# Eleven more products of zeros on TensorE between the second piece of the adjacency and the first masks

## The chip, the cores and the metric

The kernel runs on the eight NeuronCores of one Trainium2 chip. Every core runs the same program on its own eight graphs of the 64, and the cores exchange nothing. A time is the device time of one execution in microseconds (us), and it is that of the slowest core. The profiler records one execution, core by core; the "span" of a core is the time from its first to its last instruction.

## The reference

For each of 64 graphs, `x` is 128 nodes by 128 channels and `adj` a 128 by 128 matrix of integers, of which the values 1 to 4 name relations. Cut to what matters:

```python
def reference(x, adj, ...):
    x = x + gnn(layernorm(x), adj, weight, bias)
    x = x + ffn(layernorm(x), ln_w, ln_b, W, b)

def gnn(x, relation, weight, bias):
    masks = (relation[None] == rel_ids[:, None, None, None])   # four relations
    h = einsum('rbnm,bmd->rbnd', masks, x)
    return einsum('rbnd,rdo->bno', h, weight) + bias

def ffn(x, ...):                                               # 30 steps, one after the other
    h = h + 0.01 * tanh(h)
    h = h * sigmoid(h)
    h = layernorm(h, ln_w, ln_b)
    h = einsum('bsc,dc->bsd', h, W) + b
```

## The kernel before, in words

A core works on its eight graphs in four pairs ("duos", j = 0 to 3), and the duos in two waves (duos 0 and 1, then 2 and 3). There is no scheduler: each engine has its program written out by hand, and semaphores join the programs.

**Loads.** SyncE's queue loads `x_in` in three pieces (duo 0, duo 1, duos 2 and 3), and then the weights. ScalarE's queue loads the adjacency `adj_in` in the same three pieces, each with a semaphore of its own (`adj_loaded[0]` to `adj_loaded[2]`). ScalarE casts the first two pieces to `adj_b` (L329), GpSimd (POOL) the third (L282).

**The first layer, before the loop.** VectorE (DVE) takes statistics of `x_in` (L397), forms the inverse root of the variance by a scan in three steps (L415, L422, L426), compares the adjacency with 1 to 4 to make `mask` (L465), and makes the normalized `x` in two half-precision parts: the "high" part (L452), and the "low" part (L459), which is the rest against the normalized `xn` of ScalarE (L337). TensorE's function `gather` (L592) multiplies a part with the masks of a graph, 128 by 512 elements to an accumulation bank; ScalarE copies the sum to `h_sb` (L343); TensorE's function `weigh` (L604) multiplies it with the four relation weights; DVE adds the result to `x` (L495), takes statistics, and makes the first `H` of the loop (L505).

**TensorE's order there** is that of its program: first `warm_up(WARM_AT_START)`, eleven products of a zero tile with itself (L610), which only wait for the zeros and whose result nobody reads; then the eight gathers of wave 0, `weigh` of graphs 0 to 2, two gathers of graphs 4 and 5 ("the second gathers"), `weigh` of graph 3, the other gathers of wave 1, and the rest of `weigh`. A further `warm_up` of ten products stands at the first step of the loop. A product of float32 operands shows in the profile as two matmul records and two weight loads, so eleven products are 22 records.

```python
pe.wait_ge(zeros_ready, 1)
warm_up(WARM_AT_START)
for j in (0, 1):
    for c in range(PARTS):
        for e in range(DUO):
            gather(j * DUO + e, c)
for g in (0, 1, 2):
    weigh(g)
gather(4, 0)
gather(5, 0)
weigh(3)
```

A first gather of wave 0 waits for the high part of its duo and for all four masks of the wave, which need the casts of both first pieces of the adjacency. The second gathers wait for the high part of duo 2.

**The loop.** Then come 30 steps of tanh, SiLU, transpose, statistics, product and scaling on all engines.

Of the kernel before, what the change touches and what calls it, by code (L numbers as in the profile page):

```python
# [89 lines left out]


WARM_AT_START = 11
WARM_BEFORE_STEPS = 10


# [10 lines left out]
def build(nc, x, adj_t, gw, vectors, fw, out):  # L106
    ctx = ExitStack()
    with ctx:
# [6 lines left out]
        def sems(name, n):  # L115
            return [sem(f"{name}{i}") for i in range(n)]
# [68 lines left out]
        def result_ps(g):  # L185

            j, e = divmod(g, DUO)
            return beside_ps[j] if e == 1 else mm_ps[j][:, 0]
# [7 lines left out]
        adj_loaded = sems("adj_loaded", 3)  # L196
# [48 lines left out]
        @block.sync  # L245
        def _(sp):
            load(sp, x_in, x, (0, 1), x_loaded[0])
            load(sp, x_in, x, (1, 2), x_loaded[1])
            load(sp, x_in, x, (2, 4), x_loaded[2])
            sp.dma_start(gw_sb[:], gw).then_inc(gw_loaded, 16)  # L250
            sp.dma_start(rows[:], vectors.rearrange("(a k) c -> a k c", a=1).to_broadcast([P, 4, P])).then_inc(
                weights_loaded, 16)
            sp.dma_start(fw_sb[:], fw).then_inc(weights_loaded, 16)
            for w in range(WAVES):
                for j in range(w * PER_WAVE, (w + 1) * PER_WAVE):
                    sp.wait_ge(o_ready[j], 1)
                for g in BY_ACT:
                    if g // WAVE == w:
                        sp.wait_ge(biased[g], STEPS)
                sp.dma_start(out[:, w * WAVE:(w + 1) * WAVE, :].rearrange("p (j g) c -> p j g c", g=DUO),  # L260
                             o_sb[:, w * PER_WAVE:(w + 1) * PER_WAVE]).then_inc(stored, 16)
            sp.wait_ge(stored, 16 * WAVES)
# [319 lines left out]
        @block.tensor  # L582
        def _(pe):
            def gather(g, c):

                j, e = divmod(g, DUO)
                pe.wait_ge((hi_ready, lo_ready)[c][j], 1)
                if c == 0:
                    pe.wait_ge(mask_ready[j // PER_WAVE], R)
                    if g >= H_BANKS:  # L590
                        pe.wait_ge(h_copied, g - H_BANKS + 1)
                done = nc.tensor.matmul(h_ps[g % H_BANKS], part[:, c, j, e], mask[:, g].rearrange("p r n -> p (r n)"),  # L592
                                        start=(c == 0), stop=(c == PARTS - 1))
                if c == PARTS - 1:
                    done.then_inc(h_summed, 1)

            def weigh(g):

                j, e = divmod(g, DUO)
                pe.wait_ge(h_copied, g + 1)  # L600
                if g == 0:
                    pe.wait_ge(gw_loaded, 16)
                for r in range(R):
                    last = nc.tensor.matmul(y_ps[j][:, e], h_sb[:, g, r], gw_sb[:, r], start=(r == 0),  # L604
                                            stop=(r == R - 1))
                last.then_inc(y_summed, 1)

            def warm_up(n):
                for _ in range(n):
                    nc.tensor.matmul(warm_ps, zeros[:], zeros[:], start=True, stop=True)  # L610

            pe.wait_ge(zeros_ready, 1)
            warm_up(WARM_AT_START)


            for j in (0, 1):
                for c in range(PARTS):
# [7 lines that stand above are left out]
            gather(4, 1)  # L625
            gather(5, 1)
            for c in range(PARTS):
                gather(6, c)
                gather(7, c)
            weigh(4)  # L630
            weigh(5)

            pe.wait_ge(w_cent_ready, 1)
            pe.wait_ge(ident_ready, 1)
            nc.tensor.transpose(wt_ps, w_cent[:], ident[:])
            nc.tensor.transpose(bt_ps, b_sum[:].to_broadcast([P, P]), ident[:]).then_inc(w_turned, 1)
            weigh(6)
            weigh(7)

            pe.wait_ge(w_eff_ready, 1)  # L640
            pe.wait_ge(b_raw_ready, 1)

            def h_plus_tanh(i, j):

                pe.wait_ge(h_ready[j], i + 1)
                if i > 0:
                    pe.wait_ge(gt_ready[j], i)
                nc.tensor.matmul(u_ps[j], ident[:], H[:, j], start=True, stop=False)  # L648
                if i == 0 and j == 0:
                    warm_up(WARM_BEFORE_STEPS)  # L650
                pe.wait_ge(tanh_ready[j], i + 1)
                nc.tensor.matmul(u_ps[j], ident[:], T[:, j], start=False, stop=True).then_inc(sum_ready[j], 1)  # L652

            def turn(i, j):
                pe.wait_ge(silu_ready[j], i + 1)
                for e in range(DUO):
                    last = nc.tensor.transpose(gt_ps[j][:, e], G[:, j, e], ident[:])  # L657
                last.then_inc(turned[j], 1)

            def product(i, g):  # L660
                j, e = divmod(g, DUO)
                pe.wait_ge(gt_ready[j], i + 1)
                nc.tensor.matmul(result_ps(g), g_t[:, j, e], w_eff[:], start=True, stop=True).then_inc(product_ready[g], 1)  # L663

            for i in range(STEPS):
                for j in SUM_BY_PE:
                    h_plus_tanh(i, j)
                for j in range(DUOS):
                    turn(i, j)
                for g in PRODUCTS:  # L670
                    product(i, g)
# [36 lines left out]
```

## Time and profile before

| what | us |
|---|---|
| median of three runs (lowest, highest) | 172.93 (172.67, 174.46) |
| the profiled execution: its own time | 171.13 |
| the profiled execution: span of the slowest core, core 2 | 169.3 |
| spans of the eight cores | 166.5 to 169.3 |

The profile's engines are PE (TensorE matmul), PEld (TensorE weight load), DVE, ACT (ScalarE), POOL (GpSimd) and SP (SyncE). "PEclk" is the granted clock of TensorE as a share of its upper level (2.4 GHz), so 0.50 is the lower level of 1.2 GHz. In the profiled execution 171.13 us of time stand beside a span of 169.3 us, so 1.83 us lie around the span. Matmuls are pipelined: the sum of single durations is longer than the stretch that they take, so a stretch is read from the start of its first record and its length.

### The profile page before, as it was taken

The page shows a single profiled execution, that of the slowest core. Times are in us where ns is not written, and L with a number is a line of the kernel's source. Part 1 is how long each engine was busy: PE and PEld are TensorE (multiplying, and loading weights), DVE is VectorE, ACT ScalarE, POOL GpSimd, SP SyncE. Part 2 cuts the span into 40 slices and gives each one's busy share as a digit, 9 for nine tenths or more (in the row PEclk, how much of TensorE's full clock was granted, in tenths as well). Part 3 has the DMA queues.
Part 4 walks back from the last instruction along what each step waited for, and adds up shares of the span by engine and source line. Part 5 has one row for each costly group of instructions (what it writes and reads, how often), then busy time and mean ns, then how long its engine had stood idle before and what let it go on. Part 6 is the DMA issues. An engine that isn't in the chain of part 4 may idle for free.

```text
span 169.3 us, 3736 instructions; the slowest of 8 cores (166.5 to 169.3 us)
## 1 busy us (share of the span) xinstructions
PE 161.3 (95%) x1084; PEld 139.9 (83%) x1084; DVE 153.8 (91%) x601; ACT 140.2 (83%) x441; POOL 37.2 (22%) x101
## 2 busy tenths in 40 slices
PE   7469999999999999999999999999999999999992
PEld 7329897878888988888888888888888888988882
DVE  1399879999999999999999999999999999999993
ACT  4066518989999999999999999999999999999991
POOL 4074060122222221112222222111222222221112
PEclk9999999999999999999999999999999999999999
DMA  5910000000000000000000000000000000000003
GB/s 100 252 36 0 6 0 0 2 2 4 0 2 0 4 0 0 2 6 0 0 0 4 2 2 0 0 4 0 0 2 4 2 0 0 0 6 0 0 0 124
DMA packets 1603, 2.38 MB, mean 14 GB/s; under 512 B 176, under 2 KB 816, under 8 KB 1584
## 3 DMA queue, kind: packets, MB, share of 16 engines
q1 hardware_dynamic: 1152, 1.64, 3.8%
q10 hardware_dynamic: 432, 0.52, 1.1%
q8 instruction: 8, 0.13, 0.3%
q14 instruction: 11, 0.09, 0.2%
HBM read 1.64 MB, written 0.52 MB: 13 GB/s over the span
## 4 chain that ended last, share of the span: by engine, by line
DVE 46%; ACT 29%; issue 11%; PE 8%; DMA 3%; ACTq 0%; DVEq 0%; SPq 0%
DVE st L397 26%; ACT T L362 19%; DVE root L426 9%; ACT V L379 5%; ACT G L367 5%; PE ps L604 4%; DVE factors L415 4%; DMA x_in<-in_x 3%; PE ps L592 3%; DVE factors L422 3%; DVE H L556 2%; DVE H L505 1%; DVE part L452 1%; DVE o_sb L556 1%; ACTq L378 0%
## 5 line engine op out<-in xcount | busy, mean ns | idle before, releaser
L663 PE MATMUL ps<-w_eff,g_t 128*128 128x128 f32 x480 | 64.4, 287 | 0.0
L663 PEld LDWEIGHTS ps<-w_eff,g_t 128*128 128x128 f32 x480 | 59.0, 190 | 1.9
L556 DVE SCALAR_TENSOR_TENSOR H<-ps,root,b_row 128x128 f32<-128x128 f32 x174 | 50.3, 345 | 0.8
L308 POOL TENSOR_TENSOR H<-V,b_row 128x128 f32<-128x128 f32 x58 | 26.4, 455 | 111.1 <-ACT V L379 111.0
L397 DVE BATCH_NORM_STATS2 st<-G 128x6 f32<-128x256 f32 x120 | 45.3, 423 | 4.2 <-ACT G L367 0.3
L362 ACT ACTIVATE T<-H 128x256 f32<-128x256 f32 x120 | 43.2, 408 | 4.1 <-DVE H L505 3.5
L652 PE MATMUL ps<-T,ident 128*128 128x256 f32 x120 | 37.6, 395 | 0.0
L648 PE MATMUL ps<-H,ident 128*128 128x256 f32 x120 | 35.9, 381 | 0.1
L371 ACT COPY g_t<-ps 128x256 f32<-128x256 f32 x120 | 35.9, 396 | 0.0
L657 PE MATMUL ps<-ident,G 128*128 128x128 f32 x240 | 32.3, 277 | 0.0
L657 PEld LDWEIGHTS ps<-ident,G 128*128 128x128 f32 x240 | 27.6, 140 | 4.7
L379 ACT ACTIVATE V<-ps,root 128x128 f32<-128x128 f32 x60 | 22.0, 367 | 10.3 <-DVE root L426 8.8
L652 PEld LDWEIGHTS ps<-T,ident 128*128 128x128 f32 x120 | 20.2, 189 | 7.6 <-ACT T L362 6.2
L540 DVE TENSOR_TENSOR U<-H,T 128x256 f32<-128x256 f32 x60 | 22.6, 417 | 0.1
L367 ACT ACTIVATE G<-ps 128x256 f32<-128x256 f32 x60 | 22.4, 374 | 0.0
L648 PEld LDWEIGHTS ps<-H,ident 128*128 128x128 f32 x120 | 18.5, 190 | 4.0 <-DVE H L505 0.5
L367 ACT ACTIVATE G<-U 128x256 f32<-128x256 f32 x60 | 21.3, 404 | 0.0
L426 DVE TENSOR_TENSOR_SCAN root<-factors,coefs 128x64 f32<-128x64 f32 x64 | 18.5, 290 | 0.0
L415 DVE TENSOR_SCALAR factors<-st 128x16 f32<-128x16 f32 x64 | 11.6, 181 | 0.2
L422 DVE TENSOR_SCALAR factors<-factors 128x40 int32<-128x40 int32 x64 | 10.8, 168 | 0.0
L592 PE MATMUL ps<-mask,part 128*128 128x512 f16 x16 | 5.6, 502 | 3.7 <-DVE mask L465 3.7
L604 PEld LDWEIGHTS ps<-gw_sb,h_sb 128*128 128x128 f32 x64 | 8.2, 201 | 0.7 <-issue 0.3
(46 smaller groups left out, 65.2 us busy)
## 6 DMA issues: line engine op xcount, KB each, us to landing
out<-o_sb SPq DMA_DIRECT2D x2, 256.0 KB, 2.2
adj_in<-in_adj ACTq DMA_DIRECT2D x2, 128.0 KB, 4.4
x_in<-in_x SPq DMA_DIRECT2D x2, 128.0 KB, 4.2
x_in<-in_x SPq DMA_DIRECT2D x1, 256.0 KB, 6.7
adj_in<-in_adj ACTq DMA_DIRECT2D x1, 256.0 KB, 6.8
gw_sb<-in_L_gnn_weight SPq DMA_DIRECT2D x1, 256.0 KB, 6.8
rows<-in_vectors SPq DMA_DIRECT2D x1, 256.0 KB, 6.9
fw_sb<-in_L_ffn_W SPq DMA_DIRECT2D x1, 64.0 KB, 6.8
```

Of the source, the lines that this page charges most:

```text
L308: nc.gpsimd.tensor_tensor((o_sb if final else H)[:, j, e], V[:, j, e], x1b[:, j, e] if final else b_row[:], ALU.add).then_inc(biased[g], 1)
L362: nc.scalar.activation(T[:, j], H[:, j], ACT.Tanh, scale=1.0 / HSCALE).then_inc(tanh_ready[j], 1)
L367: nc.scalar.activation(G[:, j], source, ACT.Silu, scale=1.0 / HSCALE).then_inc(silu_ready[j], 1)
L371: nc.scalar.copy(g_t[:, j], gt_ps[j]).then_inc(gt_ready[j], 1)
L379: nc.scalar.activation(V[:, j, e], result_ps(g), ACT.Copy, scale=root_of(g)).then_inc(scaled[g], 1)
L397: nc.vector.bn_stats(st[:, j], src[:, j].rearrange("p g c -> p c g")).then_inc(stats_ready[j // PER_WAVE], 1)
L426: nc.vector.tensor_tensor_scan(root[:, w], factors[:, w], coefs[:, factor_of(n)], 0.0, ALU.mult, ALU.add).then_inc(root_op[w], 1)
L556: done = stt(out=(o_sb if final else H)[:, j, e], in0=result_ps(g), scalar=root_of(g), in1=x1b[:, j, e] if final else b_row[:], op0=ALU.mu ...
L648: nc.tensor.matmul(u_ps[j], ident[:], H[:, j], start=True, stop=False)
L652: nc.tensor.matmul(u_ps[j], ident[:], T[:, j], start=False, stop=True).then_inc(sum_ready[j], 1)
L657: last = nc.tensor.transpose(gt_ps[j][:, e], G[:, j, e], ident[:])
L663: nc.tensor.matmul(result_ps(g), g_t[:, j, e], w_eff[:], start=True, stop=True).then_inc(product_ready[g], 1)
```

## The change

TensorE gets one more wait and eleven more products of zeros, between the products of zeros at the start and the first gather. The wait is for the second piece of the adjacency. Nothing else is changed; later lines of the kernel move down by one (from L93 on) or by four (from L616 on).

```diff
 WARM_AT_START = 11
+WARM_AFTER_LOAD = 11
 WARM_BEFORE_STEPS = 10
...
             pe.wait_ge(zeros_ready, 1)
             warm_up(WARM_AT_START)
 
+            pe.wait_ge(adj_loaded[1], 16)
+            warm_up(WARM_AFTER_LOAD)
+
 
             for j in (0, 1):
                 for c in range(PARTS):
```

On TensorE, at the start of its program, the order before was this (`ps<-zeros` is a product of zeros, `ps<-mask,part` a gather, `ps<-gw_sb,h_sb` a product of `weigh`):

```order
L610 MATMUL ps<-zeros 128x128 [waits zeros_ready]
L610 MATMUL ps<-zeros 128x128 x10
L592 MATMUL ps<-mask,part 128x512 [waits mask_ready0,hi_ready0] x2
L592 MATMUL ps<-mask,part 128x512 [waits lo_ready0] x2
L592 MATMUL ps<-mask,part 128x512 [waits mask_ready0,hi_ready1] x2
L592 MATMUL ps<-mask,part 128x512 [waits lo_ready1] x2
L604 MATMUL ps<-gw_sb,h_sb 128x128 [waits gw_loaded,h_copied]
```

At the same place of TensorE's program it is now this, with the same names:

```order
L611 MATMUL ps<-zeros 128x128 [waits zeros_ready]
L611 MATMUL ps<-zeros 128x128 x10
L611 MATMUL ps<-zeros 128x128 [waits adj_loaded1]
L611 MATMUL ps<-zeros 128x128 x10
L593 MATMUL ps<-mask,part 128x512 [waits mask_ready0,hi_ready0] x2
L593 MATMUL ps<-mask,part 128x512 [waits lo_ready0] x2
L593 MATMUL ps<-mask,part 128x512 [waits mask_ready0,hi_ready1] x2
L593 MATMUL ps<-mask,part 128x512 [waits lo_ready1] x2
L605 MATMUL ps<-gw_sb,h_sb 128x128 [waits gw_loaded,h_copied]
```

Two rows came in ahead of the first gather; every gather and every product behind it stands in the same order as before, and the programs of the other engines are the same.

## Rows read from the trace of the kernel before

**Rows 1.** Spans and mean granted TensorE clock, four of eight cores.

```profile
core 2: 169.3 us, clock 1.000
core 3: 166.7 us, clock 0.999
core 5: 168.9 us, clock 0.977
core 6: 169.0 us, clock 1.000
```

**Rows 2.** Chain that ended last, core 2, 0 to 27 us: start, length, what.

```profile
9.84 3.57 PE ps L592 x8
13.41 3.00 PE ps L604 x24
16.41 0.43 PE ps L592 x2
...
22.92 0.43 DVE x L495
...
24.52 0.30 DVE root L426
```

**Rows 3.** Timeline, core 2: start, length, engine, line, operation, count [idle before <-releaser].

```profile
1.06 5.06 PE L610 MATMUL ps<-zeros 128*128 128x128 f32 x22 [1.06 <-DVE zeros L393]
...
7.04 0.41 ACT L329 CAST adj_b<-adj_in 128x256 f16<-128x256 int32 x1 [3.00 <-DMA adj_in<-in_adj]
...
9.84 3.57 PE L592 MATMUL ps<-mask,part 128*128 128x512 f16 x8 [3.72 <-DVE mask L465]
...
10.13 0.74 DVE L459 TENSOR_TENSOR part<-xn,part 128x256 f16<-128x256 f32 x2
...
14.80 1.10 DVE L452 TENSOR_SCALAR part<-x_in,st,root 128x128 f16<-128x128 f32 x4
...
17.84 0.42 DVE L495 TENSOR_TENSOR x<-ps,xg 128x256 f32<-128x256 f32 x1 [0.41 <-PE ps L604]
...
22.92 0.42 DVE L495 TENSOR_TENSOR x<-ps,xg 128x256 f32<-128x256 f32 x1 [0.65 <-PE ps L604]
...
23.09 2.39 PE L610 MATMUL ps<-zeros 128*128 128x128 f32 x20
```

**Rows 4.** Timeline, core 3, TensorE's first wave.

```profile
1.05 5.05 PE L610 MATMUL ps<-zeros 128*128 128x128 f32 x22 [1.05 <-DVE zeros L393]
...
7.50 0.59 PE L592 MATMUL ps<-mask,part 128*128 128x512 f16 x2 [1.39 <-DVE mask L465]
...
8.25 1.47 PE L592 MATMUL ps<-mask,part 128*128 128x512 f16 x6 [0.16 <-DVE part L459]
...
9.56 2.84 PE L604 MATMUL ps<-gw_sb,h_sb 128*128 128x128 f32 x24
```

**Rows 5.** Chain that ended last, core 3, 0 to 27 us.

```profile
12.25 1.17 DVE part L452 x2
13.42 0.05 issue
13.46 0.60 PE ps L592 x2
...
21.99 0.30 DVE root L426
```

**Rows 6.** Stretches of 1 us, core 5: PE, PEld, DVE, ACT, POOL busy (count), PEclk, DMA, GB/s.

```profile
8.00:9.00 1.00, 0.53 (x2) 0.21 (x2) 1.00 (x4) 1.00 (x4) 0.67 (x1) 0.50 0.28 92
```

**Rows 7.** Chain that ended last, core 5, 0 to 27 us.

```profile
9.52 2.74 PE ps L592 x6
12.26 3.79 PE ps L604 x24
16.05 0.43 PE ps L592 x2
...
24.16 0.30 DVE root L426
```

**Rows 8.** Timeline, core 5, DVE's high parts of wave 1.

```profile
13.72 1.10 DVE L452 TENSOR_SCALAR part<-x_in,st,root 128x128 f16<-128x128 f32 x4
```

**Rows 9.** Stretches of 1 us, core 1, around its first gathers.

```profile
7.00:8.00 1.00, 0.73 (x3) 0.32 (x4) 0.81 (x3) 0.93 (x3) 0.00 (x0) 0.95 0.94 344
8.00:9.00 1.00, 1.00 (x3) 0.30 (x2) 0.97 (x3) 0.49 (x1) 0.20 (x1) 0.50 0.86 199
```

## The prediction, made before the run

> **What bounds the kernel now.** I read the spans of the cores first, because the time is that of the slowest core. Core 2 ends last with 169.3 us; cores 5 and 6 follow with 168.9 and 169.0, and core 3 ends at 166.7 [rows 1]. The reader is to ask what makes 2.6 us of difference between cores that run the same program.
>
> The second view is the chain of waits of core 2 up to the loop [rows 2]. From 9.84 us it is TensorE alone: eight gathers (3.57 us), 24 records of weigh (3.00), then the second gathers at 16.41, and so on without a gap until DVE adds the last duo at 22.92; the scan of the roots for duos 2 and 3, the last step before their first H, starts at 24.52. From that scan to the end of the span core 2 takes 169.3 - 24.52 = 144.78 us; core 3 takes 166.7 - 21.99 = 144.71 [rows 1, 5], core 5 168.9 - 24.16 = 144.74 [rows 1, 7]. So the loop is the same on each core to 0.1 us, and all of the difference is made ahead of it.
>
> The third view is the timeline of that part. In core 3 six gathers take 1.47 us, 0.245 each [rows 4]. In core 5 six take 2.74, 0.457 each [rows 7], and there the granted clock reads 0.50, the lower of its two levels [rows 6]. Core 2's eight take 3.57, 0.446 each [rows 2], so I take them to run at the lower level too. Its mean clock reads 1.000 [rows 1], but a record of the clock can't make a product that takes twice as long a fast one; I go by the durations. What TensorE did before: its zeros ended at 6.12 in core 2 (1.06 + 5.06), and the first gather came at 9.84, after 3.72 us of idling for the masks [rows 3]; in core 3 the idling was 1.39 us [rows 4]. So a late second piece of the adjacency costs twice: work starts late, and it then runs at the lower level.
>
> **The change part by part.** It adds a wait and 22 records of zeros on TensorE, and removes and moves nothing else. Queued behind the new wait are all the gathers, and ScalarE's copies and DVE's additions wait for those.
>
> *The wait itself* costs nothing: the masks, for which the first gather waits anyway, are made from the same piece after its cast. In core 2 the cast starts at 7.04 [rows 3], which I take as the moment of landing.
>
> *The burst.* At the upper level 20 records of zeros take 2.39 us (the ten products at the loop's first step), so 22 take 2.39 x 1.1 = 2.63; at the start of core 2 the 22 took 5.06 [rows 3]. These are the two ends. At the first, the burst runs from 7.04 to 9.67 and is over 0.17 us before the first gather can start: hidden under the wait for the masks. At the second it lasts until 12.10. I take the first for the sum, because the idling before the burst is now only 7.04 - 6.12 = 0.92 us, less than the 1.39 us after which core 3 gathered at the upper level [rows 4].
>
> The Trainium skill, page "TensorE: Matmul & The Clock Gate", section "What's actually happening", speaks against counting eleven products: the lower level is the array's default, lasting work releases it, and what is issued until then runs slowly, however many products that is. By that rule a burst that finds the clock down pays its 5.06 us and ends at 12.10; by the 2.39 us row it ends at 9.67. The trace agrees with the rule so far as core 2's own first burst shows it, 22 records in 5.06 us.
>
> *The gathers and weigh of wave 0.* With the clock kept up, the first two gathers start at 9.84 as before. The other six wait for the low parts, of which DVE has the first ready halfway through 10.13 to 10.87, so at 10.50 [rows 3]. Six gathers at core 3's 1.47 us give about 12.0, and 24 records of weigh at core 3's 2.84 us [rows 4] about 14.9. Before, weigh ended at 16.41 [rows 2]. TensorE would be 1.5 us earlier.
>
> *What is late next.* The second gathers need DVE's high part of duo 2. In core 2 DVE makes four such halves from 14.80 on in 1.10 us [rows 3], so two are ready at 15.35, and with the 0.05 us of issue that core 3 shows [rows 5] the second gathers start at 15.40. TensorE's gain is cut there from 1.5 to 16.41 - 15.40 = 1.01 us, and 0.50 us of idling appears ahead of them, which also covers a burst that ends up to half a microsecond late.
>
> *From there to the scan.* Core 2 takes 24.52 - 16.41 = 8.11 us now [rows 2]. Core 3, where TensorE already waits for the high part, takes 21.99 - 13.46 = 8.53 [rows 5], as DVE's and POOL's work fall together otherwise. The changed core 2 will be in core 3's position, so I take 8.53: the scan starts at 15.40 + 8.53 = 23.93, **0.59 us earlier**. With 8.11 the gain is 1.01, the upper bound for core 2. DVE's idling before its additions, 0.41 + 0.65 = 1.06 us [rows 3], allows as much. The lower bound comes with the slower rival below.
>
> *The other cores.* Core 5 by the same steps: two high halves at 13.72 + 0.55 + 0.05 = 14.32 [rows 8], plus 8.53 gives 22.85 against 24.16, a gain of 1.31 (1.73 with 8.11). Core 3 pays: its zeros end at 6.10, the burst at 8.73, where the first gather started at 7.50. Eight gathers and 24 records behind it (1.47 x 8/6 = 1.96, and 2.84) end at 13.53, by 0.07 us later than its second gathers at 13.46; it lies 2.6 us behind the slowest core, so this price is invisible. Core 2 stays the slowest, at 169.3 - 0.59 = 168.7.
>
> **The sum.** In the profiled execution's own time 171.13 - 0.59 = 170.54 us. The median of the runs lies 1.80 us higher, at 172.93; the profile doesn't show why, and I carry the difference over: 172.93 - 0.59 = 172.34, say **172.3 us**, or 0.3% faster. About 1%, 1.73 us, is what a measurement of this kernel can tell from no change, so this reads as no change.
>
> **The rivals.**
>
> *A larger gain.* If the slowest core of most executions is one like core 5, where weigh ran at the lower level too (3.79 us against 2.84 [rows 4, 7]), and the stretch behind takes 8.11 us, the gain is 1.73 us: 171.2. For it speaks that the median lies above the profiled execution, so landings may be later there; against it, that it needs the best of both numbers.
>
> *No gain: the clock falls all the same.* In core 1 the clock still read 0.95 on average while the first gathers began, and 0.50 in the next microsecond [rows 9]: it fell while TensorE worked, after an idle stretch that was already over. If the burst only postpones such a fall into the gathers, the burst is hidden, the gathers stay at 0.45 us each, and the time stays 172.9. Against it: the burst fills 2.63 of the 3.72 us that were idle in core 2.
>
> *Slower: the burst itself runs at the lower level and holds the gathers back.* It would end at 12.10 instead of 9.84 in core 2. If the clock then is up, eight gathers and 24 records end at 12.10 + 1.96 + 2.84 = 16.90, and the scan starts at 16.90 + 8.11 = 25.01, 0.49 us late: 173.4, still within 1%. If zeros don't raise the clock at all, the whole chain moves by 12.10 - 9.84 = 2.26 us: 175.2. It decides once the burst ends more than half a microsecond after the first gather could start. For it: in core 2 all 22 zeros of the first burst stayed slow, and its gathers were slow again. Against it: core 3's first burst was just as slow (5.05 us), and its gathers, 1.39 us later, ran at the upper level [rows 4].
>
> **How the numbers follow.** The forecast, a gain of a few tenths to 1.3 us, gets 0.62; the larger gain 0.14; no gain 0.15; the slower rival 0.09, of which a little stays within 1%. So faster by over 1% has 0.14, slower by over 1% 0.08, and no change 0.78. The range goes down to the full 1.73 us off the median with a little for the runs' own spread, 171.0. Upward the runs alone reached 174.46 from 172.93, and the milder slow case stands at 173.4: I end at 174.2, which leaves out the 175.2.
>
> **What would show it right or wrong.** In the changed profile the late cores should show 22 more records of zeros in about 2.6 us, six gathers in about 1.47 us instead of 2.74, a wait of TensorE for DVE's high part ahead of the second gathers, and an unchanged 144.7 us from the scan on. A burst of about 5 us, gathers at 0.45 us each behind it, or DVE idling longer than 1.06 us ahead of its additions would make the prediction wrong; so would slowest cores whose scan doesn't move at all.

## The result, and the profile after

Over 20 runs of each kernel the median went from 172.62 us (170.31 to 174.46) to 170.87 us (170.15 to 171.80). The ratio of the compared runs is 0.9935, with a 95% interval from 0.9914 to 0.9957: the change makes the kernel faster by 0.65%, some 1.1 us. The ratio leaves out runs more than 1.5% above the fastest of their kernel, and of the kernel before six of the twenty times lie above that line (172.86 us), which is why it shows less than the medians, 1.75 us apart. The forecast was 172.93 to 172.3, or 0.34%: the right direction, and about half of the measured gain. From 172.93 the ratio gives 171.8 us, inside the stated range of 171.0 to 174.2; the median of the changed kernel's twenty runs, 170.87, lies just under its lower end.

The spans of the changed kernel's profiled execution, for the cores of [rows 1]:

```profile
core 2: 169.0 us, clock 0.987
core 3: 167.9 us, clock 1.000
core 5: 167.6 us, clock 1.000
core 6: 167.2 us, clock 0.999
```

Cores 5 and 6 are down by 1.3 and 1.8 us, core 3 is 1.2 us later, core 2 hardly moved. But pieces of the input land at other moments in each execution: in core 5 the second piece of the adjacency now landed at 4.34 us instead of 6.06. Single spans of two executions don't compare; the way from the landing (the start of the cast) to the last root scan ahead of the loop is a better measure. Core 4 of the changed kernel is a late core, with a landing at 6.35. Its timeline, to be laid beside [rows 3, 4]:

```profile
6.37 2.72 PE L611 MATMUL ps<-zeros 128*128 128x128 f32 x22 [0.86 <-DMA adj_in<-in_adj]
...
9.88 1.47 PE L593 MATMUL ps<-mask,part 128*128 128x512 f16 x6 [0.17 <-DVE part L460]
...
11.18 2.84 PE L605 MATMUL ps<-gw_sb,h_sb 128*128 128x128 f32 x24
...
14.74 0.61 PE L593 MATMUL ps<-mask,part 128*128 128x512 f16 x2 [0.71 <-DVE part L453]
```

The burst takes 2.72 us, the gathers and weigh run at core 3's old durations, and TensorE now idles 0.71 us for DVE's high part ahead of the second gathers. The chain of the same core from there, as [rows 5]:

```profile
14.74 0.61 PE ps L593 x2
...
23.21 0.30 DVE root L427
```

That is 8.47 us to the scan, and 23.21 - 6.35 = 16.86 us from the landing. Core 2 went otherwise. Its timeline, answering to [rows 3]:

```profile
7.37 0.41 ACT L330 CAST adj_b<-adj_in 128x256 f16<-128x256 int32 x1 [2.97 <-DMA adj_in<-in_adj]
7.39 4.35 PE L611 MATMUL ps<-zeros 128*128 128x128 f32 x22 [2.07 <-DMA adj_in<-in_adj]
...
11.57 1.89 PE L593 MATMUL ps<-mask,part 128*128 128x512 f16 x8
...
13.30 2.84 PE L605 MATMUL ps<-gw_sb,h_sb 128*128 128x128 f32 x24
```

One stretch of it, with the columns of [rows 6]:

```profile
8.00:9.00 1.00, 1.00 (x7) 1.00 (x7) 1.00 (x6) 0.00 (x0) 0.36 (x1) 0.50 0.33 114
```

TensorE had idled 2.07 us when the piece landed, the granted clock went to 0.50 inside the burst, and the burst took 4.35 us. It ended at 11.74, and the gathers directly behind it, with no wait of their own in the chain (compare [rows 2]):

```profile
11.74 1.73 PE ps L593 x8
13.46 2.68 PE ps L605 x24
16.14 0.43 PE ps L593 x2
...
24.25 0.30 DVE root L427
```

Even so the gathers ran fast, and the scan came 24.25 - 7.37 = 16.88 us after the landing, as in core 4. In the kernel before that way was 24.52 - 7.04 = 17.48 in core 2 and 24.16 - 6.06 = 18.10 in core 5 [rows 3, 7].

The landing of the adjacency is a good mark on late cores only. The chain of core 2 does start with it; that of core 4 starts with the second piece of `x_in`, which landed 0.20 us before the cast of the adjacency began, and those of the early cores 0, 3, 5 and 6 start with the third piece of `x_in`. From the chains of cores 2, 4 and 0, in this order (start, length):

```profile
1.17 6.17 DMA adj_in<-in_adj
...
1.18 4.97 DMA x_in<-in_x
...
1.65 8.51 DMA x_in<-in_x
```

So an early landing of the adjacency alone does not put a core ahead, as core 0 shows: its adjacency landed at 4.59, and its scan, at 23.27, is no earlier than core 4's.

Each execution lists the span and the mean granted clock of its eight cores. Taken over all executions that a comparison counts, this shows more than one profile can:

| kernel | executions | cores with a mean clock under 0.995 | median span of the slowest core, us |
|---|---|---|---|
| before (beside the first four experiments) | 29 | 132 of 232 | 170.4 |
| changed | 20 | 4 of 160 | 168.6 |

In 23 of these 29 executions of the kernel before the slowest core is one whose mean clock is 0.980 or less, as core 5 with 0.977 in [rows 1]; in the changed kernel it never is. So the slowest core's span came down by 1.8 us; where the two kernels ran side by side again, in the last two sets of experiments, by 1.5 (170.15 to 168.6, and 170.2 to 168.7). The time around that span rose from a median of 1.87 to 2.19 us and took some of it back; what that 0.3 us is, nothing here shows.

The count needs care: a low mean shows a fall that was recorded, but a mean of 1.000 does not show a fast core. The durations of the profiled executions are the safer count. In the kernel before, five of eight cores have gathers at the slow pace of about 0.45 us (cores 0, 1, 2, 5 and 6), though only three of them have a mean under 0.995. In the three profiled executions of the whole change, this one and the two below, the gathers of all 24 cores take about 0.25 us each.

### The profile page after: what moved, and what is told of

It is laid out like the page before. It is cut to its first block, busy times and chain, and to the rows that moved or that the text cites. A ratio compares the mean times of both kernels' runs of the same rounds, so it can differ in the third digit from the quotient of the medians.

```text
span 169.0 us, 3780 instructions; the slowest of 8 cores (167.2 to 169.0 us)
## 1 busy us (share of the span) xinstructions
PE 162.7 (96%) x1106; PEld 142.5 (84%) x1106; DVE 153.6 (91%) x601; ACT 140.1 (83%) x441; POOL 36.7 (22%) x101
## 4 chain that ended last, share of the span: by engine, by line
DVE 44%; ACT 29%; issue 11%; PE 9%; DMA 4%; ACTq 1%; DVEq 0%
DVE st L398 26%; ACT T L363 19%; DVE root L427 9%; ACT V L380 5%; ACT G L368 5%; PE ps L605 4%; DVE factors L416 4%; DMA adj_in<-in_adj 4%; DVE factors L423 3%; PE ps L611 3%; PE ps L593 2%; DVE H L557 2%; DVE H L506 1%; DVE o_sb L557 1%; ACTq L379 0%
## 5 line engine op out<-in xcount | busy, mean ns | idle before, releaser
L611 PE MATMUL ps<-zeros 128*128 128x128 f32 x64 | 11.0, 348 | 3.1 <-DMA adj_in<-in_adj 2.1
L611 PEld LDWEIGHTS ps<-zeros 128*128 128x128 f32 x64 | 10.6, 260 | 3.4 <-DMA adj_in<-in_adj 2.3
```

## The experiments

All edits are against the changed kernel. The theory: the burst keeps TensorE's clock at its upper level, or brings it back there, before gathers and weigh of wave 0, and that alone is the gain. The rivals are in the expectations. A measured figure without another name is the ratio to the kernel before, with its 95% interval.

**The wait alone.**

```diff
-WARM_AFTER_LOAD = 11
+WARM_AFTER_LOAD = 0
```

> Only the new wait, without the eleven products. Theory (the burst keeps or brings TensorE's clock to its upper level before the gathers of wave 0): nothing of the gain is left, ratio 1.000 within 0.3%; the cores whose second piece lands late show six gathers in about 2.74 us again, and from the landing (start of the cast) to the root scan of duos 2 and 3 they take 17.5 to 18.1 us. Rival (the wait, or another alignment of the instructions, made the gain): ratio 0.993 to 0.995, as with the whole change.

Measured: 0.9958 (0.9915 to 1.0), which decides nothing. Of the core records 41 of 72 have a mean clock under 0.995, as before the change. The profile shows where the cost sits. Core 0, landing 6.80 (the `L453` row is DVE making the high parts of wave 1):

```profile
9.62 1.01 PE L593 MATMUL ps<-mask,part 128*128 128x512 f16 x2 [4.13 <-DVE mask L466]
...
11.34 2.74 PE L593 MATMUL ps<-mask,part 128*128 128x512 f16 x6 [0.70 <-DVE part L460]
...
13.87 3.35 PE L605 MATMUL ps<-gw_sb,h_sb 128*128 128x128 f32 x24
...
14.51 1.10 DVE L453 TENSOR_SCALAR part<-x_in,st,root 128x128 f16<-128x128 f32 x4
...
17.06 0.60 PE L593 MATMUL ps<-mask,part 128*128 128x512 f16 x2
...
25.34 0.29 DVE L427 TENSOR_TENSOR_SCAN root<-factors,coefs 128x64 f32<-128x64 f32 x1
```

Core 1 of the same execution, landing 6.66:

```profile
9.37 3.32 PE L593 MATMUL ps<-mask,part 128*128 128x512 f16 x8 [3.50 <-DVE mask L466]
...
12.52 2.84 PE L605 MATMUL ps<-gw_sb,h_sb 128*128 128x128 f32 x24
...
14.33 1.10 DVE L453 TENSOR_SCALAR part<-x_in,st,root 128x128 f16<-128x128 f32 x4
...
15.20 0.59 PE L593 MATMUL ps<-mask,part 128*128 128x512 f16 x2
...
23.49 0.29 DVE L427 TENSOR_TENSOR_SCAN root<-factors,coefs 128x64 f32<-128x64 f32 x1
```

Both gather slowly. Core 0 needs 25.34 - 6.80 = 18.54 us to the scan, core 1 only 23.49 - 6.66 = 16.83, no more than with the burst. In core 1 the eight gathers came in one run and weigh was fast again (2.84 us), so that the second gathers, at 15.20, stood only 0.27 us behind the moment when DVE's high part allowed them (14.33 + 0.55 + 0.05 = 14.93); in core 0 DVE's low parts came late, so that the last six gathers, slow as well, began only at 11.34, weigh was slow too (3.35), and the second gathers were late by 17.06 - 15.11 = 1.95 us. I had expected 17.5 us or more on each core with slow gathers: that was wrong for core 1. The kernel before has such a core too: core 0, landing 6.03, took 3.63 us for eight gathers and 2.84 for weigh, and needed 16.84 us to the scan. Because the time had told nothing apart, the same kernel ran once more:

> The wait alone once more, since its first ratio, 0.9958 with an interval from 0.9915 to 1.0, told the theory and the rival not apart. Theory (the clock): 0.996 to 1.003, a share of core records with a mean clock under 0.995 of about one half as in the kernel before, and slowest cores of 170 us or more. Rival (the wait made a part of the gain): 0.995 or less.

Measured: 1.0008 (0.9969 to 1.0047), 36 of 72 core records under 0.995, a median of 170.4 us for the slowest core. Taken together, 0.9958 and 1.0008 show no gain from the wait; a share in the gain of some tenths of a percent they don't exclude.

**Twenty-two products at the start, no wait.**

```diff
-WARM_AT_START = 11
-WARM_AFTER_LOAD = 11
+WARM_AT_START = 22
+WARM_AFTER_LOAD = 0
...
-            pe.wait_ge(adj_loaded[1], 16)
```

> Twenty-two products at the start without the new wait, so the same number of zeros in one stretch. Theory: they end at 1.06 + about 7.3 = 8.4 us on every core, whatever has landed; the gathers run at the upper level (six in 1.47 us), a late core no longer finds the clock down in its burst, and the time is that of the whole change or up to 0.4 us less: ratio 0.990 to 0.995 to the kernel before. Rival (the moment matters: the burst must come right before the gathers): cores that land at 7 us or later gather slowly again, and the ratio is 0.996 or more.

Measured: 0.995 (0.9911 to 0.9989), 7 of 80 core records under 0.995. A gain is there without the wait, by its centre most of it, so the products make it; that the place behind the wait is better the times don't show. The rival holds for single cores: core 5, landing 6.62, has its zeros done at 7.63, idles 1.40 us, and its clock falls in the middle of its gathers. Its timeline:

```profile
9.03 0.59 PE L593 MATMUL ps<-mask,part 128*128 128x512 f16 x2 [1.40 <-DVE mask L466]
...
10.07 2.03 PE L593 MATMUL ps<-mask,part 128*128 128x512 f16 x6 [0.46 <-DVE part L460]
...
11.89 3.98 PE L605 MATMUL ps<-gw_sb,h_sb 128*128 128x128 f32 x24
```

Two stretches of it (PEclk is the third number from the right):

```profile
10.00:11.00 1.00, 0.93 (x4) 0.37 (x5) 1.00 (x3) 0.50 (x2) 1.00 (x2) 0.92 0.00 0
11.00:12.00 1.00, 1.00 (x4) 0.64 (x4) 0.97 (x4) 0.87 (x3) 1.00 (x3) 0.50 0.00 0
```

The first two gathers ran fast, the clock went down during the next six (2.03 us instead of 1.47), and weigh took 3.98 us instead of 2.84. This core needed 23.98 - 6.62 = 17.36 us to the scan; the other late cores, 2 and 6, 16.84 and 16.89.

**No zeros ahead of the gathers.**

```diff
-WARM_AT_START = 11
-WARM_AFTER_LOAD = 11
+WARM_AT_START = 0
+WARM_AFTER_LOAD = 0
...
-            pe.wait_ge(adj_loaded[1], 16)
```

> No products of zeros ahead of the gathers at all (those at the first step of the loop stay). Theory: every core gathers at the lower level, six in about 2.74 us, and takes 17.5 to 18.1 us or more from the landing to the root scan; the late cores are as late as before, so the ratio is 1.000 to 1.008. Rival (the clock of the gathers isn't what costs): ratio 1.000 and 16.9 us on the early cores as before.

Measured: 0.9984 (0.9952 to 1.0016): the eleven products that the kernel before makes at its start are worth nothing that can be measured. The centre is below the 1.000 to 1.008 that I gave, though not apart from it. All eight cores gather slowly (0.44 to 0.47 us each), and need 17.09 to 19.27 us from the landing to the scan; cores 0 and 1, with 17.21 and 17.09, stay under the 17.5 that I had expected. Yet none of this kernel's 88 core records has a mean clock under 0.995: the record leaves out the lower level at which the gathers ran. Core 2 and core 6 of the experiment before make a pair that differs in little but the clock. Core 2 without zeros, landing 6.16:

```profile
8.87 1.01 PE L593 MATMUL ps<-mask,part 128*128 128x512 f16 x2 [8.87 <-DVE mask L466]
...
10.68 2.74 PE L593 MATMUL ps<-mask,part 128*128 128x512 f16 x6 [0.80 <-DVE part L460]
...
13.21 4.08 PE L605 MATMUL ps<-gw_sb,h_sb 128*128 128x128 f32 x24
...
17.14 0.60 PE L593 MATMUL ps<-mask,part 128*128 128x512 f16 x2
...
25.43 0.29 DVE L427 TENSOR_TENSOR_SCAN root<-factors,coefs 128x64 f32<-128x64 f32 x1
```

Core 6 with twenty-two products at the start, landing 6.14:

```profile
8.91 0.59 PE L593 MATMUL ps<-mask,part 128*128 128x512 f16 x2 [0.20 <-DVE mask L466]
...
10.73 1.47 PE L593 MATMUL ps<-mask,part 128*128 128x512 f16 x6 [1.23 <-DVE part L460]
...
12.04 2.84 PE L605 MATMUL ps<-gw_sb,h_sb 128*128 128x128 f32 x24
...
14.72 0.59 PE L593 MATMUL ps<-mask,part 128*128 128x512 f16 x2
...
23.03 0.29 DVE L427 TENSOR_TENSOR_SCAN root<-factors,coefs 128x64 f32<-128x64 f32 x1
```

The landings lie 0.02 us apart, and the six gathers start within 0.05 us of each other. At the lower level they take 1.27 us longer and weigh 1.24 us longer, and the scan is 25.43 - 23.03 = 2.40 us later. That is the largest price of the low clock seen here on a late core. In the kernel before it was smaller: cores 5 and 6, landing at 6.06 and 6.10, had their scans at 24.16 and 24.19, some 1.2 us later than with the 16.9 us from the landing that the late cores of the changed kernel need. The Trainium skill, page "TensorE: Matmul & The Clock Gate", section "What's actually happening", puts the penalty of the ramp below 1% of a typical kernel's span; here it is 2.40 us of 170.3, or 1.4%, on the core that ends last, and the measurement decides. In the time of the kernel, the whole change gains 0.4 to 1.1%.

**Twice as long a burst.**

```diff
-WARM_AFTER_LOAD = 11
+WARM_AFTER_LOAD = 22
```

> The wait and twenty-two products behind it. Theory with the price of a burst that lasts too long: 44 records at 0.12 us take 5.3 us from the landing, the first gathers come about 2.4 us later than the masks allow, eight gathers and 24 records of weigh (1.73 + 2.68 us in the chain of core 2 after) follow, so the second gathers stand 5.3 + 4.4 = 9.7 us behind the landing, where the whole change has 8.0 to 8.7, and the time is 1.0 to 1.7 us above that of the whole change: ratio to the kernel before 0.999 to 1.005. Rival (zeros cost nothing, they fill idle time): ratio 0.993 as with eleven.

Measured: 0.9966 (0.993 to 1.0003), below the range that I gave though not apart from it. The mechanism is there. Core 3, landing 6.22:

```profile
1.05 10.80 PE L611 MATMUL ps<-zeros 128*128 128x128 f32 x66 [1.05 <-DVE zeros L394]
...
11.69 1.89 PE L593 MATMUL ps<-mask,part 128*128 128x512 f16 x8
...
16.09 0.59 PE L593 MATMUL ps<-mask,part 128*128 128x512 f16 x2
```

The second gathers stand 16.09 - 6.22 = 9.87 us behind the landing (9.7 expected), and the way to the scan is 17.7 to 19.2 us on every core. But all cores are held back alike, only one core record in 96 has a low mean clock, and the slowest core's median span, 169.2 us, lies 0.6 above that of the whole change and still below the 170.4 of the kernel before.

**Five products behind the wait.**

```diff
-WARM_AFTER_LOAD = 11
+WARM_AFTER_LOAD = 5
```

> The wait and five products behind it. Theory: ten records take 1.2 us, so some 1.5 us of idling are left ahead of the first gather; some of the late cores fall to the lower level (a share of low-clock cores between the 0.57 of the kernel before and the 0.03 of the whole change), and the ratio lies between, 0.994 to 0.999. Rival (any product right after the landing is enough): as the whole change, 0.993 and a share under 0.1.

Measured: 0.9944 (0.9902 to 0.9986), 9 of 96 core records under 0.995, a median of 168.95 us for the slowest core. Share and span lie between, nearer to the whole change, and the ratio doesn't tell the two apart; a share of 0.09 is also what the rival asked for, so it isn't excluded that five do as well. A fall can follow another wait too: core 1, landing 4.32, waited 1.93 us for the relation weights, and the clock fell just after weigh had begun (0.57 on average from 11 to 12 us, 0.50 in the two microseconds behind):

```profile
10.89 4.55 PE L605 MATMUL ps<-gw_sb,h_sb 128*128 128x128 f32 x24 [1.93 <-DMA gw_sb<-in_L_gnn_weight]
```

**Eighteen products at the start, and the whole change beside it.**

```diff
-WARM_AT_START = 11
+WARM_AT_START = 18
```

> Eighteen products at the start, then the wait and eleven. Theory: the first burst ends at 6 to 7 us instead of 5.2 to 6.1, so a core whose second piece lands at 7.4 us no longer finds the clock down in its second burst; on early cores the second burst ends by about 9.5 us, ahead of the third piece. Ratio 0.988 to 0.995, that is the whole change or up to 0.3 us less; no core above 17.0 us from a late landing to the root scan. Rival (more zeros hold the early cores back): their spans pass 168.7 us and the ratio is 0.996 or more.

> The whole change again, beside the next two kernels. Theory: ratio 0.990 to 0.996; every core's six gathers in about 1.47 us; 16.8 to 16.9 us from the landing to the root scan on cores whose second piece lands later than 5.5 us. Rival (the first comparison was luck of the landings): ratio 0.997 or more.

Measured: 0.9868 (0.9817 to 0.9919) with eighteen, 0.9891 (0.9845 to 0.9936) for the change as it is. With eighteen no core record of 40 is under 0.995; for the change 2 of 48 are. Once more, with more runs:

> Eighteen products at the start, the wait, eleven products, once more beside the whole change, as six runs each left the two apart by 0.0023 with intervals of 0.005. Theory (the late cores' second burst no longer starts slow): 0.001 to 0.003 below the whole change. Rival (the late cores of the whole change lose nothing by it, as their way from the landing to the root scan was 16.9 us like the others'): the same ratio within 0.001.

> The whole change beside the two. Theory: 0.989 to 0.994, six gathers in about 1.47 us on every core, the share of low-clock core records under 0.1. Rival: 0.997 or more.

Measured: 0.994 (0.9912 to 0.9968) and 0.9956 (0.9924 to 0.9987), with 0 of 96 and 2 of 96 core records under 0.995. Eighteen lies ahead by 0.0023 and 0.0016. The sign is the same both times, but the intervals overlap: it isn't shown to be better. What lead there is doesn't come from the late cores, as the theory had it: the slowest core's median span is the same for both kernels (168.6 and 168.6, then 168.75 for eighteen and 168.7), and only the time around it is shorter with eighteen (1.88 against 2.29 us, then 1.85 against 2.31), for which nothing here shows a reason. Of the expected ratios, the first two came out below their ranges and the last, 0.9956, above its range; the ways to the scan were 16.8 to 17.0 us on the late cores of the changed kernel in the first of the two rounds, as expected, and up to 17.14 with eighteen (landing 5.86), where I had expected none above 17.0. The whole change came out faster than the kernel before in all three comparisons, by 0.4 to 1.1%.

## Why the prediction was right, and where it was too small

**The loop doesn't vary: right.** From the scan to the end of the span core 4 takes 168.1 - 23.21 = 144.89 us and core 2 takes 169.0 - 24.25 = 144.75.

**The wait costs nothing: right.** Alone it gave 0.9958 and 1.0008, neither apart from no change.

**The burst at 2.63 us: right for core 4 (2.72), wrong for the core that ended last.** I had taken the 0.92 us of idling ahead of it from one execution of core 2. In the next its zeros ended at 5.32, the piece landed at 7.39, and the burst took 4.35 us, near the end of 5.06 that I had kept for the slower rival and one of the signs of being wrong that the prediction names. So that rival's first half occurred, burst slow and gathers held back; its second half, that this makes the core slower, didn't. The zeros did raise the clock before the gathers began, and the sum that I had made for this rival was too long: from the landing it had 5.06 + 1.96 + 2.84 + 8.11 = 17.97 us, and measured were 4.35, 1.73, 2.68 and 8.11 us for the same four, 16.88 in all.

**Gathers, weigh, then DVE's high part: right.** 1.47 and 2.84 us as taken from core 3, and on core 4 a wait of 0.71 us for the high part, where I had 0.50.

**The way to the scan: right on core 4.** 8.47 us for the 8.53 from core 3. From the landing that made 23.93 - 7.04 = 16.89 us in the prediction, and 16.86 were measured. That core 2 has 16.88 is luck: its burst was late and TensorE had no wait for the high part, so it came to nearly the same time on the rival's path, with 24.25 - 16.14 = 8.11 us behind the second gathers.

**Early cores pay 0.07 us: not tested as such.** The early cores of the two executions start their chains with other landings, so their spans can't be set against each other; core 0, landing 4.59, ended at 168.1, only 0.9 us ahead of the slowest core, where the prediction had an early core 2.6 us ahead.

**The sum: the term that was mis-sized.** The step was to let core 2 of the one profiled execution stand for the slowest core, 0.59 us gained, and to leave a core like core 5 to the edge of the forecast (1.31) and to the rival of the larger gain (1.73). The runs show that such a core is the usual case. The profiled execution's 169.3 us was a good one: the slowest core's median span is 170.4 us, and in 23 of 29 executions it is a core with a mean clock of at most 0.980, like core 5. A core's mean clock of 0.980 over 170 us means 0.020 / 0.5 x 170 = 6.8 us at the lower level, as long as the six gathers and weigh of core 5 take (2.74 + 3.79 [rows 7]). On such a core the price was 1.2 us in the kernel before, and it reached 2.40 us in the pair of the experiments, where slow gathers after late low parts left no slack at all. The time takes the worst of eight cores. The late landings stay as they were; what the change takes off the worst core is the low clock behind a late landing. The measured 1.1 us lies between my value for core 2 and that for core 5.

**"No gain: the clock falls all the same": not seen with the whole change.** A fall was recorded on 4 of its 160 core records, but in the one of them that was profiled, core 2, it came in the burst, and the gathers were fast. With the burst moved away from the landing the rival's fall did occur, in the gathers of core 5, and falls were recorded on 7 of 80. It is not what decides.

## What to carry to other kernels

Where a kernel's time is that of the slowest of several cores, read the spans and the mean clocks of all cores over all executions before working out a gain from one: a price that one profile shows at half a microsecond may be one or two on the core that usually ends last. A burst of idle products is worth placing where it fills the wait ahead of the real ones, and it should end about when they can start: at twice the length the slowest core's span was some 0.6 us longer again, though the ratio, 0.9966, isn't told apart from that of the whole change. A mean clock near 1.000 is no proof that the products ran fast; their durations are. Slow products cost only what they push past the next engine's delivery, so look for that delivery first.

## What the runs showed of the hardware that I had not expected

- The clock can fall after TensorE has gone back to work. With twenty-two products at the start core 5 idled 1.40 us, gathered twice at full pace, and only then did the clock fall (0.92 on average in the microsecond from 10, 0.50 in the next).
- The clock's record can miss the lower level. Without zeros core 2 took 2.74 us for six gathers, the pace of 0.50 elsewhere, while its PEclk read 1.00 through all of them; the durations are the safer view.
- Eleven products at the start alone bought nothing: without them the time is the same (0.9984). The mean clocks would have misled here: with the eleven products 132 of 232 core records show a low clock, and without them none of 88 does, though all eight profiled cores gather slowly.
- The same 128 KB piece of the adjacency landed between 4.20 and 7.37 us on the eight cores of one execution of the changed kernel. The pieces of `x_in` spread too (the third landed at 10.16 us in core 0 and at 8.54 in core 6). In these landings, and not in the 30 steps, the cores' spans part.
